# Second attention: masks of the maxima added by TensorE, maxima of two heads reduced at once

### What does this kernel compute?

```python
q = apply_rope(proj(query, Wq, bq))
k = apply_rope(proj(key, Wk, bk))
v = proj(value, Wv, bv)
q = q * Dh ** (-0.5)
scores = jnp.einsum('bhqd,bhkd->bhqk', q, k)
rel = kv_idx - q_idx
mask = (rel > 0) | (rel < -WINDOW)
scores = jnp.where(mask4, neg, scores)
probs = jax.nn.softmax(scores, axis=-1)
out = jnp.einsum('bhqk,bhkd->bhqd', probs, v)
return out @ Wo.T + bo
```

### What was edited?

TensorE starts each bank of `MX` with a matmul of the identity and the masks, over all 384 columns, and the two query-key matmuls of the head accumulate on it. VectorE takes two plain maxima a step, each over both heads, and writes them negated into `qT2`. The buffers `bmax` and `masked`, GpSimd's copy `round_maxima` and the counters `mx0`, `max0` and `neg` go. The wait for the maxima of the step before stands ahead of the scores, and one signal is given a step.

```diff
             def half_of_q2(m, k):
-                if causal_band:
-                    need(sp, "neg", m, k)
-                else:
-                    need(sp, "max", m, 4 * k + 3)
+                need(sp, "max", m, 4 * k + 3)
...
                 if maxing:
                     need_slots(pe, "k1", i + 1)
                     need_slots(pe, "q1", i + 1)
-                    if not causal_band:
-                        need_latest(pe, ("max", i + 1, s - 1) if s else ("max", i, 7))
+                    need_latest(pe, ("max", i + 1, s - 1) if s else ("max", i, 7))
+                    if causal_band:
+                        for b_ in range(2):
+                            mm(MX[:, b_, 0:SPAN], ident16[:, :], masks[:, :], start=True, stop=False)
...
                 def maximum_of_head(b_):
-                    done = "max" if b_ else "max0"
-                    need_latest(pe, (done, i + 1, s - 1) if s else (done, i, 7))
                     r = slice(jb[b_] * SLOT, (jb[b_] + 1) * SLOT)
                     for t in range(TT):
                         last = mm(MX[:, b_, t * P:(2 * t + 1) * P], Q1[r, w_, g, t * P:(t + 1) * P],
-                                  K1[r, w_, g, 0:(t + 1) * P], start=True, stop=True,
+                                  K1[r, w_, g, 0:(t + 1) * P], start=False, stop=t == TT - 1,
                                   tile_position=(jb[b_] * SLOT, 0))
-                    last.then_inc(asem["mx" if b_ else "mx0"], 1)
+                    if b_:
+                        last.then_inc(asem["mx"], 1)
...
-            def round_maxima(m, s):
-                half = slice(s // 4 * 8, s // 4 * 8 + 8)
-                need(pool, "max", m, s)
-                need_q2(pool, m - 3, s // 4)
-                pool.tensor_copy(qT2[:, m % 3, :, half, DH], bmax[:, :, half]).then_inc(asem["neg"], 1)
...
             def maximum(m, s):
                 g, jp = step(s)
-                if not causal_band:
-                    need(dve, "mx", m, s)
+                need(dve, "mx", m, s)
                 h0 = g * GH + 2 * (1 - jp)
                 if causal_band:
-                    if s % 4 == 0:
-                        need(dve, "neg", m - 1, s // 4)
-                    for b_ in range(2):
-                        need(dve, "mx" if b_ else "mx0", m, s)
-                        for t, cols in enumerate((slice(0, P), slice(P, SPAN))):
-                            last = V.tensor_tensor_reduce(masked[:, b_, cols], MX[:, b_, cols], masks[:, cols], -1.0, 3.0e38,
-                                                          ALU.add, ALU.min, bmax[:, t, h0 + b_:h0 + b_ + 1])
-                        if b_ == 0:
-                            last.then_inc(asem["max0"], 1)
+                    for t, cols in enumerate((slice(0, P), slice(P, SPAN))):
+                        last = V.tensor_reduce(qT2[:, m % 3, t, h0:h0 + 2, DH], MX[:, :, cols], AX.X, ALU.max, negate=True)
                 else:
```

More of the change, by code:

```diff
@@ L103, in flamingo_kernel @@
                xl=1, cl=1, kl=1, ql=1, max=8, rd=2, on=2, ol=1, xnew=1, st=2, agg=2,
-               krot=1, qrot=1, kf=1, qf=1, qdup=1, mask=8, neg=2, max0=8, band=8)
-    rope_only = ("krot", "qrot", "kf", "qf", "neg", "max0", "band")
+               krot=1, qrot=1, kf=1, qf=1, qdup=1, mask=8, band=8)
+    rope_only = ("krot", "qrot", "kf", "qf", "band")
     columns_set = sem("r_columns_set_then_a_band_masked")
     COLUMNS_SET = 2
-    asem = {k: columns_set if k == "band" else sem("a_mask_then_mx0" if k == "mask" else "a_" + k) for k in PER}
-    asem["mx0"], PER["mx0"] = asem["mask"], PER["mask"]
+    asem = {k: columns_set if k == "band" else sem("a_" + k) for k in PER}
     slots_in = {k: [sem(f"a_{k}_in{u}") for u in range(4)] for k in ("k1", "k2", "q1")}
@@ L929, in attention @@
             qr = sb("q_swapped", [P, TT, D], F32)
-            bmax = sb("neg_max", [P, TT, H], F32)
-            masked = sb("masked_scores", [P, 2, SPAN], F32)
             rows_xn[1] = sb("rows_xn", [P, 2, TT, D], F32)
@@ L1499, in gpsimd @@
                         mask(i, s)
-                    if causal_band and s % 4 == 3 and 0 <= i + 1 < B:
-                        round_maxima(i + 1, s)
                     route(i, s)
```

### Where does the old version spend its time?

How to read it: one execution, slowest core, us unless ns; L and a number is a source line. 1 busy time by engine, 2 the same in 40 slices (tenths; PEclk the granted TensorE clock), 3 DMA queues, 4 the chain that set the end, 5 groups by cost and what they waited for, 6 DMA issues and landing times.

```text
span 1734.6 us, 45190 instructions
## 1 busy us (share of the span) xinstructions
PE 1574.6 (91%) x16664; PEld 1225.8 (71%) x16664; DVE 1234.3 (71%) x3644; ACT 1001.2 (58%) x1742; POOL 832.8 (48%) x1108
## 2 busy tenths in 40 slices
PE   4799999879899999999999788998888699999997
PEld 3465666548788888888888545666564489898874
DVE  5788888857546655555667679988987356857767
ACT  5477878666445544544533445676654468777752
POOL 4255657787510000100064555554586253677755
PEclk9799999999999999999999869999998899999999
DMA  6555645232365455365454343332344456899954
GB/s 194 127 120 120 140 112 140 57 107 86 85 214 182 134 181 183 121 206 186 131 159 135 91 96 86 74 71 63 65 84 119 183 180 209 278 297 294 314 160 146
DMA packets 297597, 257.00 MB, mean 148 GB/s; under 512 B 197936, under 2 KB 270044, under 8 KB 296105
## 3 DMA queue, kind: packets, MB, share of 16 engines
q1 hardware_dynamic: 271144, 168.81, 36.4%
q0 software_dynamic: 26240, 85.32, 15.0%
HBM read 102.94 MB, written 107.74 MB: 121 GB/s over the span
## 4 chain that ended last, share of the span: by engine, by line
PE 59%; DVE 20%; issue 7%; POOL 7%; ACT 5%; DMA 1%; SPq 0%; DVEq 0%; POOLq 0%; ACTq 0%
PE ps L1887 17%; PE ps L1918 9%; PE ps L2403 6%; PE ps L1080 5%; PE ps L2378 4%; PE ps L1115 3%; DVE a_masked_scores L1541 3%; PE ps L1156 3%; PE ps L2346 3%; DVE a_qT L1546 3%; POOL routed L852 2%; DVE x_res L887 2%; PE ps L2363 1%; POOL a_probs L1439 1%; DVE m_hidden L2041 1%
## 5 line engine op out<-in xcount | busy, mean ns | idle before, releaser
L1887 PE MATMUL ps<-m_xT,m_w_halves 128*128 128x256 f16 x3360 | 413.5, 273 | 0.0
L1887 PEld LDWEIGHTS ps<-m_xT,m_w_halves 128*128 128x128 f16 x3360 | 329.0, 98 | 38.9 <-ACT a_probs L1305 0.4
L1305 ACT ACTIVATE a_probs<-ps 128x1024 f32<-128x1024 f32 (+1 forms) x256 | 234.9, 917 | 153.0 <-PE ps L1115 151.3
L1972 ACT ACTIVATE m_hiddenT<-m_hidden 128x256 f16<-128x256 f32 x280 | 116.5, 416 | 213.2 <-DVE m_hidden L2041 213.2
L1918 PE MATMUL ps<-m_w_halves,m_hiddenT 128*128 128x256 f16 x1680 | 231.2, 274 | 8.6 <-DVE m_hiddenT L2046 5.8
L1439 POOL TENSOR_TENSOR a_probs<-a_probs,a_half_above 128x512 f32<-128x512 f32 x128 | 164.3, 1285 | 133.9 <-ACT a_probs L1305 133.3
L1842 POOL DMA_DIRECT2D expert_out<-m_y x40 | 29.1, 728 | 380.9 <-DVE m_y L2029 188.8
L2046 DVE TENSOR_TENSOR m_hiddenT<-m_hidden,m_hiddenT 128x256 f16<-128x256 f32 x280 | 120.2, 429 | 124.5 <-ACT m_hiddenT L1972 124.2
L1546 DVE TENSOR_REDUCE a_qT<-ps 128x4 f16<-128x1024 f32 x128 | 156.6, 1224 | 46.9 <-PE ps L1124 45.8
L1115 PE MATMUL ps<-a_Q,a_K 32*128 32x256 f16 (+1 forms) x2048 | 156.2, 265 | 36.3 <-DVE a_qT L1546 25.8
L1918 PEld LDWEIGHTS ps<-m_w_halves,m_hiddenT 128*128 128x128 f16 x1680 | 163.7, 98 | 32.8 <-DVE m_hiddenT L2046 10.9
(11 more groups left out here) (315 smaller groups left out, 3122.6 us busy)
## 6 DMA issues: line engine op xcount, KB each, us to landing
routed<-m_zeros POOLq DMA_DIRECT2D x32, 768.0 KB, 4.1
r_space<-routed SPq DMA_DIRECT2D x48, 512.0 KB, 5.3
routed_out<-m_y SPq DMA_DIRECT2D x48, 512.0 KB
r_w_load<-in_L_w SPq DMA_DIRECT2D x24, 896.0 KB, 7.0
dispatched<-r_x_halves SPq DMA_DIRECT2D x10, 1024.0 KB, 4.9
expert_out<-m_y POOLq DMA_DIRECT2D x40, 256.0 KB, 2.6
a_ctx_in<-in_ctx SPq DMA_DIRECT2D x32, 256.0 KB, 2.9
m_experts_load<-in_L_experts SPq DMA_DIRECT2D x18, 384.0 KB, 3.6
```

The costliest lines, as they stand in the source:

```text
L1305: A(pr[:, g % 2, 2 * jp:2 * jp + 2, :], SC[:, :, 0:SPAN], ACT.Exp, scale=1.0 / math.sqrt(DH)).then_inc(asem["ex"], 1)
L1887: last = mm(psum[:, v % HB, m * CH:(m + 1) * CH], wh[u][:, ws_, m, d_ * F0 + f_ * P:d_ * F0 + (f_ + 1) * P], xT[:, q % XB, xs_ * KT + d_, ...
```

### What were the times without the change?

| quantity | value |
|---|---|
| device time, median of 3 runs | 1730.63 us |
| profiled execution, its own time | 1736.34 us |
| its span | 1734.6 us |
| mean granted TensorE clock | 0.963 of full speed |
| PE busy | 1574.6 us (91%) |
| PEld busy | 1225.8 us (71%) |
| DVE busy | 1234.3 us (71%) |
| ACT busy | 1001.2 us (58%) |
| POOL busy | 832.8 us (48%) |

### What did the forecast say?

The prediction took TensorE and VectorE together to bound the second attention: 42 us more on TensorE, about 20 absorbed by idle time and a quicker VectorE, leaves plus 22 us, 1753 us, between 1724 and 1778.

### Faster or slower?

The kernel now needs 0.89% more time.

The changed kernel takes 1747.25 us (median of 8 runs, 1742.43 to 1751.69) against 1731.06 us before (8 runs). The ratio is 1.0089, with a 95% interval of 1.0069 to 1.0109: slower by 0.9%, some 16 us. That is the side that was forecast, a little less than forecast, and inside the range; but it falls in "within 1%", not in "slower by over 1%", which had been given the larger chance.

The account below looks back on a forecast made before the run.

Parts of the forecast that it names:

- within 1%: Whole kernel: the case that the time stays within 1% of the kernel before, given chance 0.28.
- slower by over 1%: Whole kernel: the case that the time rises by more than 1%, given chance 0.58.
- TensorE and VectorE bound the stage together: Second attention: between 1100 and 1150 us VectorE is busy 46.73 us of 50 and TensorE 47.56.
- VectorE's busy time overstates its saving: Second attention: fused instructions overlap, about 1.1 us a step in the chain; new reductions 0.94; gain 0.15, some 20 us.
- TensorE gains 0.33 us a step, 42 us in all: Second attention: two added matmuls of 384 columns a step take about 0.33 us, 42 us in all.
- about 20 of it absorbed by idle time and by a quicker VectorE: Second attention: of TensorE's 42 us more, about 20 vanish in idle time and VectorE's saving, leaving plus 22 us.
- the wait named beside it: Ahead of the scores: TensorE now waits for both heads' maxima, already idling 21.9 us for that result; no size added.
- plus 22: Whole kernel: the forecast's net slowdown in us, giving 1753 us.
- waits for other things: TensorE, 1000 to 1350 us: only about 40 us idle, much of it in stretches waiting for other things.
- The strongest way to the other side: Second attention: VectorE alone sets the pace, its 20 us saved arrive, 1712 us; faster by over 1% had chance 0.14.

Follow-up runs that it names:

- the mask matmuls alone: Kernel before, plus a 384-column mask matmul ahead of each head's maxima; waits by head and VectorE's fused mask-and-minimum kept: 1802.73 us, ratio 1.0413.

### Why was the prediction right, and where its sum was not?

The main cause of the slowdown is TensorE's time. The two mask matmuls of 384 columns occupy it 0.33 us a step, 42 us over 128 steps, in a stage where it was already the busier of two nearly full engines; with them left out, and all else as in the changed kernel, the ratio to the kernel before went from 1.0089 to 0.9967, which is 21 us.

The prediction said that TensorE and VectorE bound the stage together. That held. Both levers move the time: the masks' 21 us for TensorE, and for VectorE 16 us, the difference between two kernels with the same waits and no mask matmuls, one with the old maxima (ratio 1.0060) and one with the new (0.9967). GpSimd's copy of the maxima goes along in that 16 us and was not taken apart. The sizes are known to some 5 us: the same 16 us are 12 by the difference of the two medians.

The prediction said that VectorE's busy time overstates its saving, and that the real one is 0.15 us a step, 20 us. That held in the chain, where about 1.1 us of fused instructions became 0.94, and 12 to 16 us of the 20 arrived in the time, though the summed durations in 950 to 1350 us fell by far more, from 107.2 + 72.0 + 42.1 = 221 us to 87.8 + 54.3 = 142 us. Whoever had read the 79 us as a gain would have forecast a large speed-up.

The prediction said that TensorE gains 0.33 us a step, 42 us in all. That held: the chain of the changed kernel shows 0.33 us for the pair.

One step of the sum failed, its last, "about 20 of it absorbed by idle time and by a quicker VectorE", with the wait named beside it and given no term. The runs lead from the kernel before to the changed one in three steps. Merging the waits of the two heads, alone, costs 10 us (ratio 1.0060): TensorE's idle time for the maxima goes from 20.1 to 37.1 us in 1000 to 1350 us. The quicker maxima then bring 16 us. The masks then cost 21 us, as 21 of their 42 are absorbed. So 37 us stood against the 42 where the prediction had 20, and 10 us were left out: 42 - 21 - 16 + 10 = 15 us. As the three are steps between the two kernels, they must add up to the measured 0.9%; the sum is no check of them, and in another order each could have another size. That plus 22 came near is in part luck: a relief 17 us too small stood beside a cost of 10 us left out. This is also why the larger chance, slower by over 1%, was not what came. The prediction also put much of TensorE's idle time down to waits for other things; of the 39.5 us idle in 1000 to 1350 us of the kernel before, 20.1, a half, were waits for VectorE's maxima.

The strongest way to the other side, that VectorE alone sets the pace, is ruled out as a whole, for then the masks could not have cost 21 us. A kernel on that side does exist, though it leaves the masks out: without the mask matmuls the new maxima run 0.3% faster than before.

The trace shows what absorbs the half of the masks' time. The stage, from the start of its first maxima to the start of its last, takes 336.9 us without the masks and 356.1 us with them. TensorE is idle 46.6 us of the one and 32.9 us of the other, so 14 us of the 42 went into idle time. TensorE's busy time, in which the ends of matmuls are modelled, rises by 33 us only and not by 42; the missing 9 us go with a higher granted clock, 0.98 in the stage with the masks and 0.94 without. The clock is no accident of one profile: over whole executions it is 0.968 to 0.976 in all 8 runs with the masks and 0.959 to 0.967 in all 10 without. That the clock alone is worth the 9 us was not shown. A second pair of the same matmuls cost 30 us of its 42, as less idle time was left.

### What carries over to other kernels?

Price a move from one engine to another by what it takes in each engine's chain, not by busy time: overlapping instructions were 1.73 us a step in sum (221 us by 128) and 1.1 us in the chain. Where two engines are both some 90% busy, work moved from one to the other is paid for there, and the waits that the move merges must have a term of their own; here 16 us saved stood against 21 for the matmuls and 10 for the wait. As far as these runs go, a matmul on all 128 rows that must join small ones on 32 rows goes at their edge, beside another of 128 rows, and not between them.

### What did the runs show of the hardware?

The cost of a 128-row matmul between 32-row ones was not expected. The same two mask matmuls a step cost 21 us next to the other 128-row masks; together between the first and second scores 18 us more; and parted, one ahead of each head's maxima, 67 us more than at the edge (1814.95 us). A step's block on TensorE was 1.08, 1.29 and 1.61 us. Of the 67 us, 0.53 us by 128 steps are 68, so there nothing was absorbed any longer. How much of it is extra time at the edges and how much the lost overlap of scores with maxima was not measured apart; by an estimate from the timelines the four added edges of a step, at 0.1 us each, are 0.4 of the 0.53 us.

VectorE's reduction took 424 ns for 256 elements of PSUM and 686 ns for 512, and the first attention's 1223 ns for 1024: about 1.02 to 1.05 ns for each further element at these sizes. The Trainium skill, "VectorE: DVE Perf Modes", "The perf-mode tier table (the rule you actually need)", gives `tensor_reduce` the 1x mode everywhere; the even price per element in these rows agrees.

The granted clock of TensorE in 1000 to 1350 us, a mixture of its 1.2 and 2.4 GHz levels, was 0.94 of full speed before and 0.99 after; in the first 50 us of it 0.75 and 0.93, with TensorE busy 42.77 and 40.07 us. Without the masks the 350 us had 0.95, with the masks twice 0.98, but with the mask matmuls alone, where TensorE was busy 343.98 us of them, 0.96. Over whole executions the changed kernel had 0.968 to 0.976 in its 8 runs, the one with the masks twice 0.969 to 0.973, the one without them 0.959 to 0.967, and the kernel before 0.960 to 0.970 in the 22 beside them; with the masks parted it was 0.959 to 0.965. No rule is read from these; the clock is a difference that a sum by durations at full speed leaves out.
